# Graph attention: scores split into three bf16 parts before they are spread, with other orders on three engines

### What is the reference?

```python
q = (x @ Wq.T).reshape(N, H, C); k = (x @ Wk.T).reshape(N, H, C); v = (x @ Wv.T).reshape(N, H, C)
edge_bias = edge_attr @ We.T
scores = jnp.einsum('ehc,ehc->eh', q[dst], k[src]) / np.sqrt(C) + edge_bias
seg_max = jax.ops.segment_max(scores, dst, num_segments=N)
ex = jnp.exp(scores - seg_max[dst])
denom = jax.ops.segment_sum(ex, dst, num_segments=N)
alpha = ex / denom[dst]
out = jax.ops.segment_sum(v[src] * alpha[:, :, None], dst, num_segments=N)
```

### Which lines change?

The scores are split into three bf16 parts (high, middle, low) that add up to the float32 value: ScalarE casts the high part, VectorE subtracts it, ScalarE casts the middle part of the rest, VectorE subtracts again for the low part. The parts stand side by side as 96 columns for each half of the heads. Turn and spread take bf16 operands, and one matmul of 96 rows adds the three parts; each half has its own copy to SBUF, and its spread waits for that copy alone. The order of stages differs on VectorE, TensorE and ScalarE, and the exponential for the denominators is a stage of its own at the end of ScalarE's list.

```diff
+        THREE = 3 * C * HALF
...
-        sel_head = tile("sel_head", [P, HALF, P])
+        sel_head = tile("sel_head", [P, HALF, P], BF16)
...
-        sct = tile("sct", [P, 2, P])
+        scp = tile("scp", [P, 2, 3, C, HALF], BF16)
+        rest = tile("rest", [P, 2, C, HALF])
+        sct = tile("sct", [THREE, 2, 2, P], BF16)
...
@@ VectorE @@
+                def take_high(s):
+                    dve.wait_ge(high_made, s.nth)
+                    s.freed(dve, middle_made, 1)
+                    nc.vector.tensor_tensor(rest[:, :, :, :], by_half(sc, s.slot), scp[:, :, 0, :, :], ALU.subtract
+                                            ).then_inc(rest_made, 1)
+                def take_middle(s):
+                    dve.wait_ge(middle_made, s.nth)
+                    nc.vector.tensor_tensor(scp[:, :, 2, :, :], rest[:, :, :, :], scp[:, :, 1, :, :], ALU.subtract
+                                            ).then_inc(low_made, 1)
...
-                    (3, run_max(0)), (3, run_max(1)), (3, own_max), (2, products), (3, above_score),
-                    (4, scale_nodes), (4, load_bases), (3, node_max), (2, add_up), (3, load_first), (4, shrink),
-                    (3, raise_max), (2, add_bias), (4, merge), (0, place_one), (0, hot_one),
+                    (3, run_max(0)), (3, run_max(1)), (3, own_max), (2, products), (4, load_bases),
+                    (3, above_score), (4, scale_nodes), (3, node_max), (4, shrink), (2, add_up), (3, load_first),
+                    (3, raise_max), (2, add_bias), (4, merge), (2, take_high), (0, place_one), (2, take_middle),
+                    (0, hot_one),
                     (3, messages), (3, fall_short)], w)
@@ TensorE @@
                 def turn_scores(s):
-                    pe.wait_ge(sc_made, s.nth)
+                    pe.wait_ge(low_made, s.nth)
+                    pe.wait_ge(middle_made, s.nth)
...
                     for j in range(2):
-                        at = slice(C * HEADS * j, C * HEADS * (j + 1))
-                        last = nc.tensor.matmul(sct_ps[at, :], sc[:, s.slot, :], ident[:, :], start=True, stop=True,
-                                                tile_position=(0, C * HEADS * j))
+                        last = nc.tensor.matmul(sct_ps[:, j, :], scp[:, j, :, :, :].rearrange("p a c h -> p (a c h)"),
+                                                ident16[:, :], start=True, stop=True)
...
                 def spread_scores(s):
-                    pe.wait_ge(sct_made, s.nth)
-                    for h in range(HALF):
-                        for j in range(2):
-                            own = slice(C * HEADS * j, C * HEADS * (j + 1))
-                            last = nc.tensor.matmul(ps_bc[j][:, h * P:(h + 1) * P], sel_head[own, h, :],
-                                                    sct[own, s.slot % 2, :], start=False, stop=h == HALF - 1,
-                                                    skip_group_check=True, tile_position=(C * HEADS * j, 0))
+                    for j in range(2):
+                        pe.wait_ge(sct_made, 2 * s.nth - 1 + j)
+                        for h in range(HALF):
+                            last = nc.tensor.matmul(ps_bc[j][:, h * P:(h + 1) * P], sel_head[0:THREE, h, :],
+                                                    sct[:, s.slot % 2, j, :], start=False, stop=h == HALF - 1,
+                                                    skip_group_check=True)
...
-                    (2, mask(0)), (2, mask(1)), (3, spread_max), (3, near_max), (4, spread_scale), (4, put_nodes),
-                    (3, turn_near), (1, spread_q), (2, bias), (3, turn_max), (2, turn_scores), (3, give_back),
+                    (2, mask(0)), (2, mask(1)), (3, spread_max), (3, near_max), (4, spread_scale), (3, turn_near),
+                    (4, put_nodes), (2, bias), (3, turn_max), (1, spread_q), (3, give_back), (2, turn_scores),
                     (2, spread_scores), (0, turn_hot), (0, turn_place), (3, sum_up)], w)
@@ ScalarE @@
+                def take_high(s):
+                    act.wait_ge(sc_made, s.nth)
+                    s.freed(act, sc_turned, 1)
+                    s.freed(act, rest_made, 1)
+                    nc.scalar.activation(scp[:, :, 0, :, :], sc[:, s.slot, :].rearrange(
+                        "p (c j h) -> p j c h", j=2, h=HALF), ACT.Copy).then_inc(high_made, 1)
+
+                def take_middle(s):
+                    act.wait_ge(rest_made, s.nth)
+                    s.freed(act, sc_turned, 1)
+                    s.freed(act, low_made, 1)
+                    nc.scalar.activation(scp[:, :, 1, :, :], rest[:, :, :, :], ACT.Copy).then_inc(middle_made, 1)
...
-                    nc.scalar.activation(sct[:, s.slot % 2, :], sct_ps, ACT.Copy).then_inc(sct_made, 1)
+                    for j in range(2):
+                        nc.scalar.activation(sct[:, s.slot % 2, j, :], sct_ps[:, j, :], ACT.Copy).then_inc(sct_made, 1)
...
-                    (3, exp), (4, copy_count), (3, scale_exp), (3, copy_max), (2, copy_scores), (0, cast_place),
-                    (3, gain_exp), (0, copy_hot), (0, copy_place), (0, widen_hot)], w)
+                    (3, exp), (4, copy_count), (3, scale_exp), (2, take_high), (3, copy_max), (2, take_middle),
+                    (0, cast_place), (2, copy_scores), (3, gain_exp), (0, copy_hot), (0, copy_place), (0, widen_hot),
+                    (3, den_scale_exp)], w)
```

More of the change, by code:

```diff
@@ L648, in attend @@
         me_ps, bias_ps = ps_scale[:, 384:448], ps_scale[:, 448:512]
-        hot_ps, place_ps, sct_ps = ps_turn[:, 0:128], ps_turn[:, 128:256], ps_turn[:, 256:384]
+        hot_ps, place_ps = ps_turn[:, 0:128], ps_turn[:, 128:256]
+        sct_ps = ps_turn[0:THREE, 256:512].rearrange("p (j e) -> p j e", e=P)
         num_ps, den_ps = ps_node[:, 256:384], ps_node[AUXD:AUXROWS, 384:512]
@@ L657, in attend @@
         hot_widened, place_cast = sem("hot_widened"), sem("place_cast")
+        high_made, rest_made, middle_made, low_made = (sem(s) for s in (
+            "high_made", "rest_made", "middle_made", "low_made"))
         (hot_made, hot_turned, hot_copied, place_made, place_turned, place_copied, bias_made, q_spread, prod_made,
@@ L671, in attend @@
             "node_summed", "count_copied", "nodes_made", "scale_spread", "scaled", "placed", "added"))
-        MADE = 15
+        MADE = 16
         block = c.enter_context(nc.Block())
@@ L715, in _ @@
             pool.wait_ge(made, 10)
-            for j in range(2):
-                pool.wait_ge(made, 10 + j)
+            for part in range(3):
+                pool.wait_ge(made, 10 + part)
                 nc.gpsimd.affine_select(out=sel_head[:, :, :].rearrange("p h (c w) -> p h c w", w=W),
                                         in_=sel_head[:, :, :].rearrange("p h (c w) -> p h c w", w=W),
-                                        compare_op=ALU.not_equal, fill=1.0, base=-(C * HEADS + HALF) * j,
-                                        pattern=[[-1, HALF], [-HEADS, C], [0, W]], channel_multiplier=1
+                                        compare_op=ALU.not_equal, fill=1.0, base=-C * HALF * part,
+                                        pattern=[[-1, HALF], [-HALF, C], [0, W]], channel_multiplier=1
                                         ).then_inc(made, 1)
@@ L785, in add_bias, with by_half @@
                     nc.vector.tensor_tensor(sc[:, s.slot, :], qk[:, :], bias_ps, ALU.add).then_inc(sc_made, 1)
+                def by_half(t, k):
+                    return t[:, k, :].rearrange("p (c j h) -> p j c h", j=2, h=HALF)
+                def take_high(s):
[7 more added lines that the diff above has]
+                                            ).then_inc(low_made, 1)
                 def run_max(j):
@@ L999, in turn_hot @@
                     s.freed(pe, place_copied, 1)
-                    s.freed(pe, sct_made, 2)
+                    if not (isinstance(s.n, int) and s.n < 2):
+                        pe.wait_ge(sct_made, 2 * (s.nth - 2))
                     alone(pe)
@@ L1052, in scale_exp, with den_scale_exp @@
                                          scale=-1.0).then_inc(scale_made, 1)
+                def den_scale_exp(s):
+                    act.wait_ge(fall_made, s.nth)
                     if not (isinstance(s.n, int) and s.n < 1):
```

### What did one profiled run look like?

One profiled execution on the slowest core, in us unless ns is written; L12 is line 12 of the kernel. 1 busy time (PEld: TensorE's weight loads), 2 busy tenths in 40 slices (PEclk: granted clock), 3 DMA queues, 4 the chain that ended last, 5 costly groups with the idle time before them and its releaser, 6 DMA issues. The chain is left out here.

```text
span 5523.0 us, 154427 instructions
## 1 busy us (share of the span) xinstructions
PE 4787.7 (87%) x48650; PEld 3352.7 (61%) x48650; DVE 4241.8 (77%) x13395; ACT 2268.4 (41%) x5718; POOL 3232.6 (59%) x3351
## 2 busy tenths in 40 slices
PE   4699898999999988965999699998899995799995
PEld 2355555555555555543777477774577774577773
DVE  7577777777777777777998688885588886788886
ACT  6333333333333333363444244444544443444442
POOL 0576777766667777642000577771577773677771
PEclk9666767666666667656777899998999997999996
DMA  5544444444444444444332644443444444644446
GB/s 161 150 120 113 119 117 121 117 115 116 115 114 117 116 116 119 112 121 126 90 94 73 175 136 136 136 136 91 150 136 136 137 136 114 190 136 136 136 135 167
DMA packets 547982, 701.70 MB, mean 127 GB/s; under 512 B 216594, under 2 KB 431171, under 8 KB 547708
## 3 DMA queue, kind: packets, MB, share of 16 engines
q0 software_dynamic: 151440, 361.73, 24.7%
q1 hardware_dynamic: 396444, 338.77, 20.6%
HBM read 632.68 MB, written 67.40 MB: 127 GB/s over the span
## 5 line engine op out<-in xcount | busy, mean ns | idle before, releaser
L736 POOL DMA_INDIRECT at_kv<-kv_tab,at_idx x1568 | 1531.8, 977 | 617.7 <-issue 450.6
L2067 POOL DMA_INDIRECT ag_spill<-g_tab,ag_idx x1008 | 978.8, 971 | 829.0 <-DMA ag_idx<-spill_tab 525.9
L2252 ACT ACTIVATE ag_msg<-ag_pair 128x768 bf16<-128x768 f32 x1152 | 871.8, 808 | 1235.5 <-PE ag_pair L2182 1206.3
L2191 PE MATMUL ag_sum<-ag_hot,ag_msg 128*128 128x224 bf16 x10368 | 1095.3, 260 | 0.0
L2191 PEld LDWEIGHTS ag_sum<-ag_hot,ag_msg 128*128 128x128 bf16 x10368 | 950.4, 98 | 184.5 <-issue 183.6
L2104 DVE TENSOR_SCALAR ag_hot<-iota_win,ag_node 128x224 bf16<-128x224 bf16 x4032 | 830.0, 290 | 0.1
L2182 PE MATMUL ag_pair<-xs,ag_pick 128*32 128x384 bf16 x13824 | 675.8, 331 | 62.3 <-DVE ag_pick L2094 62.3
L2073 POOL DMA_INDIRECT ag_spill<-g_tab,ag_idx x576 | 555.0, 964 | 175.5 <-issue 163.0
L2121 DVE CAST ag_msg<-ag_pair 128x768 bf16<-128x768 f32 x576 | 547.5, 950 | 103.6 <-PE ag_pair L2182 100.7
L2182 PEld LDWEIGHTS ag_pair<-xs,ag_pick 128*32 128x32 bf16 x13824 | 319.6, 97 | 281.8 <-issue 84.7
L2094 DVE TENSOR_SCALAR ag_pick<-ag_pick,iota_p 128x1024 bf16<-128x1024 bf16 x432 | 221.6, 513 | 233.6 <-DMA ag_pick<-slot_tab 233.6
(11 more groups left out here) (332 smaller groups left out, 8182.5 us busy)
## 6 DMA issues: line engine op xcount, KB each, us to landing
ag_pick<-slot_tab SPq DMA_DIRECT2D x144, 768.0 KB
rk_hi_bc<-hi_tab SPq DMA_DIRECT2D x48, 832.0 KB
ag_spill<-g_tab,ag_idx POOLq DMA_INDIRECT x1584
at_attr<-attr SPq DMA_DIRECT2D x196, 128.0 KB
at_qd<-q_tab SPq DMA_DIRECT2D x1568, 12.0 KB
at_kv<-kv_tab,at_idx POOLq DMA_INDIRECT x1568, 2.8
tr_dv<-dinv_tab SPq DMA_DIRECT2D x72, 256.0 KB
g_tab<-xs SPq DMA_DIRECT2D x48, 384.0 KB
```

Of the source, the lines that this page charges most:

```text
L736: nc.gpsimd.indirect_dma_start(kv[:, s.slot, ch, :], None, env["kv_tab"], bass.IndirectOffsetOnAxis(ap=idx[:, s.slot, ch:ch + 1], axis=0)) ...
L2067: nc.gpsimd.indirect_dma_start(spill[:, k, o, :], None, table, bass.IndirectOffsetOnAxis(ap=idx[:, k, o:o + 1], axis=0)).then_inc(tail_in[ ...
L2191: last = nc.tensor.matmul(sum_ps[k][:, 0:WIN], row[:, part * DIM:(part + 1) * DIM], hot[:, k, ch, :], start=first and part == 0, stop=end ...
L2252: nc.scalar.activation(msg[:, p % (2 * GROUP), :, :], pair_ps[p % 3][:, :, 0:3 * DIM], ACT.Copy).then_inc(copied[p], 1)
```

### What were the times without the change?

| | |
|---|---|
| median of 3 runs | 5518.31 us (5513.74 to 5533.45) |
| profiled execution, its own time | 5524.75 us |
| span of its trace | 5523.0 us |
| PE (TensorE) busy | 4787.7 us, 87% |
| DVE (VectorE) busy | 4241.8 us, 77% |
| POOL (GpSimd) busy | 3232.6 us, 59% |
| ACT (ScalarE) busy | 2268.4 us, 41% |
| the 1568 gathers of attention on POOL | 1531.8 us busy |

### What happened to the run time?

Faster: a run takes 2.5% less time than it did.

The changed kernel takes 5382.81 us (median of 4 runs, 5381.1 to 5390.77) against 5520.93 us for the kernel before in the same rounds: a ratio of 0.975, 95% interval 0.9729 to 0.9771. That is 138 us less. The profiled execution has a span of 5379.8 us. Eight gathers belong to a block; 874 of them lie between 600 and 1800 us before and 938 after, so a block went from 10.98 to 10.23 us, and 0.75 us times 196 blocks is 147 us.

A forecast was written before the change was run, and what follows sets the result against it. TensorE was taken as fullest, at 9.9 us a block, with GpSimd's gathers as floor at 10.1 us. The engines meeting near 10.2 us would save 0.8 us in each of 196 blocks, 157 us: 5360 us, range 5310 to 5450.

The forecast's parts named there:

- The spread on TensorE gets 0.9 us cheaper a block: Spread of the scores on TensorE's in-order path: 1.8 us a block in float32, 0.9 us in bf16, so 0.9 us removed.
- The new orders take away VectorE's wait for the bias, 1.05 us a block, and that is a gain of its own: VectorE's bias add waits 1.05 us a block; new orders make the bias earlier, so VectorE nets about 0.6 us.
- All three engines meet near 10.2 us, just above the floor of the gathers: TensorE, VectorE and ScalarE were to meet near 10.2 us a block; GpSimd's untouched gathers take 10.1 us.
- The floor: GpSimd's eight gathers a block, which nothing in the change touches; reaching this floor would give about 5325 us.
- The four hand-offs lie mostly under the spread of q: Between scores and their turn, ScalarE's two casts and second copy bring four more hand-offs, mostly hidden under the spread of q.
- The halves let the maximum start earlier: Spreading the scores by halves lets VectorE's maximum start earlier; no size given.
- The strongest way to slower, a lower clock for a less busy TensorE: TensorE granted the lower clock throughout: 9.0 us grows to 10.6, a block takes 11.7 us, 5655 us; slower 0.05.

### Why was the prediction right, and which of its steps failed?

The prediction was 5360 us with a range of 5310 to 5450 us, and 5382.81 us were measured; 157 us less were forecast, 138 us came. The main cause is the bf16 form of the scores. With this form alone, in the old orders, the kernel took 5421.81 us against 5521.66 us, 100 us less, though at a higher granted clock than the kernel before. The new orders without the form took 5705.65 us, 184 us more. The two do not add up. The form shortens the way from the turn of the scores to their maximum from 2.97 to 1.52 us a block on average (1.42 us with the form alone, 3.27 us with the orders alone); the casts, and in the new orders the spread of q, fill that time ahead of the turn, which now starts 2.00 us after the scores instead of 0.46 us. At the same time VectorE no longer waits for the bias, and the way from the maximum to the next scores falls from 7.56 to 6.72 us. With turn and spread in float32 the spread of q ahead of the turn makes scores to maximum 5.34 us instead of 3.43 us.

- *The spread on TensorE gets 0.9 us cheaper a block.* Right, a little less: 1.82 us became 1.04 us, and TensorE's busy time fell from 9.9 to 8.6 us a block (9.0 us forecast).
- *The new orders take away VectorE's wait for the bias, 1.05 us a block, and that is a gain of its own.* The wait went; that it is a gain of the orders' own failed. With the orders alone the wait went too, and VectorE waited 2.76 us a block for the spread of the scores instead. In the old orders the bf16 form alone brought the wait from 114.2 us to 31.2 us in the same 1200 us: it was left in 22 blocks of 11.88 us, while the granted clock was 0.51, and gone in 91 blocks of 10.22 us. It was mostly a sign of a TensorE that ran late. What the orders add to the form is at most some 39 us (5421.81 against 5382.81 us, with overlapping intervals); the trace shows steadier blocks with them, 10.15 to 10.37 us each.
- *All three engines meet near 10.2 us, just above the floor of the gathers.* The 10.23 us came out, but not as a meeting of engines, so that the number came so close is partly luck. With seven gathers in place of eight the kernel took 5380.14 us, with one cast and both subtractions left out 5388.2 us, and with two thirds of the spread of q left out 5393.29 us. So the busy time of no one engine sets the block. One turn of the loop through TensorE, ScalarE and VectorE does, and it grew where a step on it was made later (78 us more with the first half of the spread waiting for both copies). Why it closes at just 10.24 us, the average in the changed kernel and in these three, stays open: TensorE's granted clock rises once in each block there, and no run separates the two. With two thirds of the spread of q left out, scores to maximum got 0.20 us shorter and the way back 0.20 us longer. TensorE's 1.3 us less bought only 0.75 us: VectorE now waits 0.42 us a block for the spread of the scale, and TensorE 0.45 us for the first copy of the turned scores. The floor, given as about 5325 us, does not follow from the 10.1 us a block that the forecast gave the gathers; that makes about 5340 us.
- *The four hand-offs lie mostly under the spread of q.* Right: the hand-offs alone need 1.81 us from the scores to the turn, as seen with two thirds of the spread of q left out, and in the changed kernel the turn starts after 2.00 us. Without middle and low part it starts after 1.99 us, and the time stayed.
- *The halves let the maximum start earlier.* Right, and left out of the sum. With the first half waiting for both copies the kernel took 5460.91 us, 78 us more. Of that, 0.16 us a block, some 31 us, lies between scores and maximum; the rest came with a granted clock of 0.60 instead of 0.67, whose cause is open.
- *The strongest way to slower, a lower clock for a less busy TensorE.* It did not come in the changed kernel: 0.67 before and after. That the clock matters is seen in the run with the bf16 form in the old orders, where blocks took 11.88 us while it was 0.51, near the 11.7 us forecast for the lower clock.

### What carries over to other kernels?

Where an engine is the fullest and still waits, trace the loop through the engines and add up its stages; busy time per engine only bounds it from below. Average the stages over many turns: one turn showed scores to maximum falling from 3.72 to 3.41 us, while the average went from 3.43 to 3.52 us. A wait that a reorder is to remove may be a sign of the same lateness that another part of the change already removes, so the two are not to be added. When a cut shortens one half of a loop and the time stays, look for what the other half lost. An order that pays with one form of the data can cost 184 us with another.

### What did the runs show of the hardware?

A gather that begins while VectorE multiplies the messages, which has both inputs in SBUF, is held. From the timeline after, VectorE's and GpSimd's rows:

```profile
1203.25 1.22 DVE L833 TENSOR_TENSOR at_msg<-at_kv,at_msg 128x1024 f32<-128x1024 f32 x1
...
1204.12 1.18 POOL L742 DMA_INDIRECT at_kv<-kv_tab,at_idx  x1 [0.30 <-issue]
```

It takes 1.18 us instead of 0.95 us and ends 0.83 us after the multiply. Between 600 and 1800 us all 117 gathers that begin within this multiply take 1.03 to 1.24 us and end 0.81 to 0.83 us after it; the 821 others take 0.94 to 1.03 us. A gather that began at 1200.37 us, inside the reduction of 1199.70 us with one input, took 0.95 us. So GpSimd shows no wait and yet keeps step with the loop, 10.23 us a block, which looks like GpSimd being the bound; with seven gathers a block instead of eight the time stayed (5380.14 us). The Trainium skill, SBUF — State Buffer, section "Who interferes with whom", says that a VectorE instruction with two SBUF inputs contends with a GpSimd instruction that reads SBUF, and that a reduction does not on this chip; these rows agree with both.

TensorE's clock moves inside one block. Three stretches after, in the columns of the first table:

```profile
1209.50:1210.50 1.00, 0.91 (x7) 0.62 (x6) 0.94 (x3) 0.00 (x0) 0.80 (x1) 1.00 0.63 158
1210.50:1211.50 1.00, 0.09 (x1) 0.00 (x0) 0.97 (x3) 0.00 (x0) 0.90 (x1) 0.87 0.64 182
1211.50:1212.50 1.00, 0.81 (x5) 0.52 (x7) 0.89 (x4) 0.91 (x4) 0.69 (x2) 0.50 0.39 102
```

After a microsecond with TensorE 9% busy, waiting for the maximum, the granted clock is 0.50, the level of 1.2 GHz, and the spread of q runs there: 1.47 us, where the kernel before also had spreads of q of 0.82 us (at 903.85 us, with a granted clock of 1.00). The Trainium skill, TensorE: Matmul & The Clock Gate, section "What's actually happening", says that the lower clock is the default and that activity releases it; the fall after the idle stretch agrees.

Block and clock keep step. Between 600 and 1800 us the granted clock of the changed kernel rises from 0.50 to 1.00 once in each of 117 blocks, always 6.15 to 6.28 us after the scores, and the scores are 10.24 us apart on average. With two thirds of the spread of q left out it rises 6.61 to 6.69 us after the scores, and they are still 10.24 us apart. Whether the block follows the clock or the clock the block, no run here shows.
